# Outer products moved from GpSimd to VectorE, and key sums written in blocks of 32 rows

## The diff under test

VectorE makes the outer products, between the addition of a group and its multiplication by the receptance: the product of the next group. GpSimd keeps the gathers and the low halves of weights. The rows of values are requested at later steps, since their buffers come free at another time. The two values of a group are now 8 apart (q and q + 8) in place of neighbours. The key sum of a value writes only 32 rows of the bank: four values in turn add into one block of 32 rows, and the two values of a group go to different blocks. The rows of the bank are thus ordered by value and then head in place of head and then value; the gate's weights and bias are permuted to match, and the copy after the transposes puts the features back into their order.

```diff
@@ load_values
-                src = v_dram.rearrange("(c h q j) t -> c q h j t", c=C2, h=HC, q=K // VQ)[c, q]
+                src = v_dram.rearrange("(c h j q) t -> c q h j t", c=C2, h=HC, q=K // VQ)[c, q]
...
-                    if s == max(0, 3 * n // 2 - 6):
+                    if s == max(0, (3 * (n - VR) + 2) // 2):
                         load_values(n)
@@ gpsimd
-            def outer(n):
-                c, q = GROUPS[n]
-                pool.wait_ge(unit_out, unit_end["k"])
-                pool.wait_ge(v_rep_in[n % VR], 16 * HC * (n // VR + 1))
-                if n >= 2:
-                    pool.wait_ge(scanned, 2 * VQ * (n - 1))
-                pool.tensor_tensor(holds_wait[:, 4 + n:5 + n], eps[:, 0:1], eps[:, 0:1], ALU.add)
-                pool.tensor_tensor(kv[:, n % 2], k[:, c].rearrange("p (o t) -> p o t", o=1).broadcast_to([P, VQ, T]),
-                                   v_rep[:, n % VR], ALU.mult).then_inc(kv_made, 1)
...
-            outer(0)
             for s in range(STEPS + 2):
-                for n in range(1, NG):
-                    if s == max(0, 3 * n // 2 - 3):
-                        outer(n)
@@ vector
+            def outer(n):
+                if n >= NG:
+                    return
+                c, q = GROUPS[n]
+                dve.wait_ge(v_rep_in[n % VR], 16 * HC * (n // VR + 1))
+                if n >= 2:
+                    dve.wait_ge(scanned, 2 * VQ * (n - 1))
+                dve.tensor_tensor(kv[:, n % 2], k[:, c].rearrange("p (o t) -> p o t", o=1).broadcast_to([P, VQ, T]),
+                                  v_rep[:, n % VR], ALU.mult).then_inc(kv_made, 1)
...
                     sum_ways(n)
+                    outer(n + 1)
                     weigh(n)
...
+            dve.wait_ge(mixer_in, 16 * 6)
+            dve.tensor_scalar(gate_b[:], gate_b[:], 0.5, None, ALU.mult).then_inc(vec_ready, 1)
             rank_scores()
...
-            dve.tensor_copy(key_sum[:], key_sum_in[:]).then_inc(key_sum_made, 1)
+            own.add(dve.memset(key_sum[:], 0.0))
+            own.settle()
+            dve.tensor_copy(key_sum[:, KEPT:KEPT + HC].rearrange("p (h o) -> p h o", o=1),
+                            key_sum_in[:, K - 1:K - 1 + P].rearrange("p (h v) -> p h v", v=K)[:, :, 0:1]).then_inc(key_sum_made, 1)
             dve.wait_ge(unit_out, unit_end["g"])
             own.settle()
+            outer(0)
@@ scalar
-                    act.activation(scanned_kv[:, 2 * D * h:2 * D * (h + 1)], bank[7][:], ACT.Copy, scale=0.5)\
+                    act.activation(scanned_kv[:, 2 * D * h:2 * D * (h + 1)].rearrange("p (m h v) -> p m h v", h=HC, v=K),
+                                   bank[7][:].rearrange("p (m v h) -> p m h v", h=HC, v=K), ACT.Copy, scale=0.5)\
                        .then_inc(yt_out, 1)
@@ tensor
                 for j in range(VQ):
-                    value = q * VQ + j
-                    ins = pe.matmul(bank[7][:], key_sum[:, K - 1 - value:K - 1 - value + P], fwd[:, n % 2, j],
-                                    start=value == 0, stop=value == K - 1)
+                    rows, at = divmod(q + j * (K // VQ), 4)
+                    ins = pe.matmul(bank[7][32 * rows:32 * rows + 32], key_sum[:, KEPT - HC * at:KEPT - HC * at + 32],
+                                    fwd[:, n % 2, j], start=at == 0, stop=at == 3)
                 ins.then_inc(y_ps, 1)
```

More of the change, by code:

```diff
@@ L185, in layer_zero @@
         key_sum_in = sb("key_sum_in", [P, P + K - 1], F16)
-        key_sum = sb("key_sum", [P, P + K - 1])
+        KEPT = 3 * HC
+        key_sum = sb("key_sum", [P, KEPT + HC + KEPT])
+        gate_b = sb("gate_b", [P, C2])
         eps = sb("eps", [P, TT])
@@ L252, in layer_zero @@
                    "tw": dec_w1, "decay": dec_w2.rearrange("p (o n) -> p o n", o=1), "maa": maa_w1}
+        by_value = dict(h=HC, v=K)
+        split_to = dict(weight_halves)
+        split_to["gate"] = tuple(x.rearrange("p c (o v h) -> p (c o) v h", **by_value) for x in weight_halves["gate"])
+        weights["gate"] = weights["gate"].rearrange("p c (o h v) -> p (c o) v h", **by_value)
         NX = len(xf)
@@ L320, in _ @@
             sp.dma_start(mix_w[0:32, 4, :], a["maa_w2"][4]).then_inc(mixer_in, 16)
+            sp.dma_start(gate_b[:],
+                         a["c_vecs"].rearrange("(h v) n c -> v h n c", v=K)[:, :, 9]).then_inc(mixer_in, 16)
             sp.dma_start(proj_w[:, 0], a["gate_w"]).then_inc(weight_in["gate"], 16)
@@ L448, in low_weight @@
                 pool.wait_ge(weight_h_made, SPLIT.index(what) + 1)
-                high, low = weight_halves[what]
+                high, low = split_to[what]
                 pool.tensor_tensor(low, weights[what], high, ALU.subtract).then_inc(weight_l_made, 1)
@@ L545, in _ @@
             dve.tensor_scalar(vecs[:, 1, :], vecs[:, 1, :], -1.0, None, ALU.add).then_inc(vec_ready, 1)
-            dve.tensor_scalar(vecs[:, 9, :], vecs[:, 9, :], 0.5, None, ALU.mult).then_inc(vec_ready, 1)
             dve.wait_ge(rstd_made, 1)
-            dve.wait_ge(vec_ready, 3)
+            dve.wait_ge(vec_ready, 2)
             own.settle()
@@ L827, in high_weight @@
                 act.wait_ge(weight_in[what], 16)
-                act.activation(weight_halves[what][0], weights[what], ACT.Copy).then_inc(weight_h_made, 1)
+                act.activation(split_to[what][0], weights[what], ACT.Copy).then_inc(weight_h_made, 1)
             def high_mixed(i):
@@ L874, in unit @@
                 if what == "gate":
-                    ins = act.activation(gate[:, c], ps, ACT.Tanh, bias=vecs[:, 9, c:c + 1], scale=0.5)
+                    ins = act.activation(gate[:, c], ps, ACT.Tanh, bias=gate_b[:, c:c + 1], scale=0.5)
                 elif what == "tw":
@@ L1128, in _ @@
             count_chosen()
-            pe.wait_ge(mixer_in, 16 * 5)
+            pe.wait_ge(mixer_in, 16 * 6)
             pe.wait_ge(t5_out, 2)
```

## The computation

```python
def fwd_step(S, inp):
    rt, kt, vt, wt = inp
    S = jnp.exp(wt)[..., None] * S + kt[..., None] * vt[..., None, :]
    return (S, jnp.einsum('bhk,bhkv->bhv', rt, S))
...
def bwd_step(S, inp):
    rt, kt, vt, wt = inp
    y = jnp.einsum('bhk,bhkv->bhv', rt, S)
    S = jnp.exp(wt)[..., None] * (S + kt[..., None] * vt[..., None, :])
    return (S, y)
...
y = (y_f + y_b).transpose(1, 0, 2, 3).reshape(B, T, D)
y = y * jax.nn.sigmoid(dx @ gate_w + gate_b)
# then a normalization per head, times g, times Wo
```

## Where the time went without the edit

| What | Value |
|---|---|
| Time, median of 3 runs (lowest to highest) | 440.4 us (439.97 to 442.43) |
| Profiled execution: its own time, and span of its slowest core | 443.09 us, 441.4 us |
| Spans of the 8 cores | 425.2 to 441.4 us |
| Busy: TensorE, VectorE, ScalarE, GpSimd | 377.1, 291.9, 154.8, 127.7 us |
| Key sums, line 1094: TensorE | 37.3 us in 64 matmul passes |
| Outer products, line 501: GpSimd | 39.4 us in 16 instructions |
| Up products, line 1048: TensorE idle before them, until weights landed | 9.3 us (page), 21.0 us with the weight loads' records |

### One profiled run, no edit

The page is one execution under the profiler, slowest core; times in us unless marked ns, Lnnn a source line. Parts: engine busy times, 40 slices in busy tenths (PEclk is TensorE's granted clock), DMA queues, the critical chain, the costliest instruction groups (busy, mean ns, idle before and its releaser), DMA issues. The chain is left out here.

```text
span 441.4 us, 5461 instructions; the slowest of 8 cores (425.2 to 441.4 us)
## 1 busy us (share of the span) xinstructions
PE 377.1 (85%) x1928; PEld 228.9 (52%) x1928; DVE 291.9 (66%) x423; ACT 154.8 (35%) x302; POOL 127.7 (29%) x112
## 2 busy tenths in 40 slices
PE   1757778799999995999899789239999999999997
PEld 1422236465666662666565467116444444867666
DVE  4879259999999998699745053466988335247012
ACT  1443362111212111202124353026456556174860
POOL 3466453233334345254408420623000000030000
PEclk9996699888888886788888899758999999999999
DMA  7994787699699549870795993200000000000001
GB/s 178 263 301 176 145 216 208 203 268 242 123 290 299 91 94 248 221 255 27 236 322 164 322 332 88 87 20 0 1 0 1 2 0 2 1 0 0 4 1 49
DMA packets 22107, 60.48 MB, mean 137 GB/s; under 512 B 6256, under 2 KB 12944, under 8 KB 20032
## 3 DMA queue, kind: packets, MB, share of 16 engines
q1 hardware_dynamic: 18864, 42.09, 35.9%
q0 software_dynamic: 2784, 17.70, 12.9%
q10 hardware_dynamic: 432, 0.34, 0.3%
HBM read 54.08 MB, written 6.03 MB: 136 GB/s over the span
## 5 line engine op out<-in xcount | busy, mean ns | idle before, releaser
L1048 PE MATMUL b_bank<-b_up_w,b_xgT 128*128 128x384 f32 (+2 forms) x300 | 92.7, 464 | 9.8 <-DMA b_up_w<-in_ffn_up,b_weight_row 9.3
L1048 PEld LDWEIGHTS b_bank<-b_up_w,b_xgT 128*128 128x128 f32 x300 | 61.1, 217 | 44.3 <-issue 21.2
L1074 PE MATMUL b_bank<-b_down_w,b_work 128*128 128x256 f32 x180 | 54.6, 437 | 0.3
L840 ACT ACTIVATE b_work<-b_bank 128x384 f32<-128x384 f32 (+1 forms) x30 | 13.9, 464 | 99.6 <-PE b_bank L1048 99.6
L696 DVE TENSOR_TENSOR_SCAN b_fwd<-consts,b_kv 128x512 f32<-128x512 f32 x32 | 40.1, 1253 | 3.5 <-ACT b_g L885 3.5
L1094 PE MATMUL b_bank<-b_fwd,b_key_sum 128*128 128x512 f32 x64 | 37.3, 714 | 3.9 <-DVE b_fwd L709 3.9
L1629 ACT ACTIVATE b_prob<-b_bank 128x384 f32<-128x384 f32 (+1 forms) x72 | 35.4, 541 | 14.5 <-PE b_bank L1811 14.3
L1074 PEld LDWEIGHTS b_bank<-b_down_w,b_work 128*128 128x128 f32 x180 | 34.7, 213 | 10.4 <-issue 6.1
L709 DVE TENSOR_TENSOR b_fwd<-b_fwd,consts 128x1024 f32<-128x1024 f32 x16 | 39.5, 2471 | 0.6
L501 POOL TENSOR_TENSOR b_kv<-consts,b_v_rep 128x1024 f32<-128x1024 f32 x16 | 39.4, 2461 | 0.0
L698 DVE TENSOR_TENSOR_SCAN b_bwd<-b_kv,consts 128x511 f32<-128x511 f32 x32 | 38.2, 1193 | 0.0
(11 more groups left out here) (255 smaller groups left out, 582.1 us busy)
## 6 DMA issues: line engine op xcount, KB each, us to landing
b_up_w<-in_ffn_up SPq DMA_DIRECT2D x8, 1408.0 KB, 9.9
b_v_rep<-scratch_v SPq DMA_DIRECT2D x128, 64.0 KB, 3.5
b_down_w<-in_ffn_down SPq DMA_DIRECT2D x8, 768.0 KB, 11.9
b_v_rep<-in_ffn_up SPq DMA_DIRECT2D x4, 768.0 KB, 13.1
scratch_xg<-b_zeros SPq DMA_DIRECT2D x1, 1920.0 KB, 14.3
b_xg<-scratch_xg SPq DMA_DIRECT2D x15, 128.0 KB, 3.6
scratch_yg<-b_work SPq DMA_DIRECT2D x15, 128.0 KB
ffn<-in_ffn_down SPq DMA_DIRECT2D x1, 1536.0 KB, 15.8
```

Source lines behind the costliest of these rows:

```text
L1048: ins = pe.matmul(ps[:, to:to + size], xgT[:, j % 2, c], up_w[:, j % NW, c, first:first + size], start=c == 0, stop=c == C2 - 1)
L1074: ins = pe.matmul(bank[6][:, 0:D], hidT[0:size, j % 2, m], down_w[0:size, j % NW, m], start=m == 0, stop=m == HT0 - 1)
```

## On the chip

New time over old: 0.963, so faster.

The changed kernel takes 424.1 us (median of 4 runs, 422.47 to 428.39); before took 440.8 us beside it. The ratio is 0.963 (95% interval 0.956 to 0.971), that is 16.7 us less.

A forecast was written before the change was run, and what follows sets the result against it. VectorE and TensorE were taken to bound the expert loop together; with both relieved, VectorE sets the pace and saves about 13 us, taken as 12 for weight-load waits, giving 428.5 us, range 420 to 437.

The forecast's parts named there:

- VectorE: In the expert loop's groups, VectorE's cost falls from 9.4 to 8.5 us; sixteen groups save about 13 us.
- Relief counts only if it reaches both engines: In the expert loop, about 65 to 270 us, TensorE and VectorE run out together, so both must be relieved.
- The key sum's new time: On TensorE, a group's key sum falls from 2.28 us to 1.1 to 1.2 with two row blocks in turn.
- what it saves: The key sums on TensorE save about 1.1 us per group.
- its worth: The shorter key sums take some 17 us in all off TensorE, part of it hidden behind VectorE.
- weight loads already make TensorE wait now and then: In the expert loop, weight loads might not keep up with TensorE; the saving was taken as 12 us, not about 13.
- The rival, late rows of values: Value rows land late for VectorE; over 1.5 us waiting in 13 groups gives about 447 us; chance of slower 0.06.

## Afterwards

### Why the forecast held in size and missed in part of its reasons

The forecast was 428.5 us, range 420 to 437, with a saving of 12 us; 424.1 us were measured, a saving of 16.7 us.

**The main cause.** GpSimd's outer products now run on VectorE. With that alone, and the key sums untouched, the kernel took 414.9 and 416.3 us beside 443.3 us, about 28 us less. It acts in two ways. VectorE's own work in the stretch of the groups (from its first instruction of a group to the start of its last multiplication) fell from 154.8 to 139.2 us, because its additions and multiplications no longer stand still while GpSimd multiplies. And its idle time there fell from 12.4 to 2.1 us, because the gathers of expert weights no longer stand behind outer products in GpSimd's stream: on one core the first one issues at 128 us in place of 162. With the whole change kept, and GpSimd merely made to wait where the products had stood, 5 to 9 us were lost again (432.8 against 423.8 us by the medians, ratios to the kernel before of 0.975 and 0.963). The key sums in blocks of 32 rows give nothing: alone they took 444.7 us beside 443.3, ratio 1.002, and with the outer products moved and the values of a group neighbours, the stretch of the groups is 141.3 us with either form of the key sums. The order of values that goes with the blocks, the two of a group 8 apart in place of neighbours, costs 5 to 7 us by the medians.

**VectorE: right.** The forecast took 9.4 us per group down to 8.5, some 13 us in 16 groups, by reading the same multiplication at 1.22 us with GpSimd idle and at twice that on average. Addition, outer product and multiplication came out at a median of 1.22 us each (single additions still took 3.5), and VectorE's busy time fell by 15.6 us, a little more than forecast; on one core its scans too took 3.9 us less (81.0 to 77.1). The Trainium skill, "SBUF — State Buffer", section "SBUF: two separate sides", says that VectorE, with two inputs in SBUF as here, and GpSimd share a port pair that the one that starts first takes for its whole instruction while the other blocks; the trace agrees: a VectorE multiplication that began beside a GpSimd product of 2.40 us took 3.46 us, and ended 1.1 us after the product did (kernel before, core 2; start, us, engine, line):

```profile
102.34 2.40 POOL L501 TENSOR_TENSOR b_kv<-consts,b_v_rep 128x1024 f32<-128x1024 f32 x1
102.37 3.46 DVE L709 TENSOR_TENSOR b_fwd<-b_fwd,consts 128x1024 f32<-128x1024 f32 x1
```

**"Relief counts only if it reaches both engines": wrong.** That step came from a window of 20 us in which TensorE and VectorE were both full. It was read on a core with a granted clock of 0.81. In the same window of the same execution core 4, at 1.00, has VectorE busy for 19.90 us as well, but TensorE for 17.25; and on core 5, at 0.94 in the groups, TensorE was busy for 140.5 of their 166.1 us. With the outer products alone moved, TensorE was busy for 136.1 of 140.6 us and VectorE for 139.2: nearly full is not yet the limit.

**The key sum's new time: right; what it saves: too high; its worth: none.** A group's key sum, four passes read at 2.28 us, was to take 1.1 to 1.2 us once its two values go to different blocks of 32 rows. It took 1.05, where two values of one block take 1.90. But the 2.28 us belong to a clock of 0.81; at 1.00 the old form takes 1.88, so the saving is some 0.8 us per group and not 1.1. The Trainium skill, "TensorEngine Tiling (Array Packing)", section Tiling Modes, says that separate column tiles of 32 run in parallel; the trace agrees with that 1.05 against 1.90. All this takes 13 us of TensorE's busy time off (30.5 to 17.7 us), but on a path that VectorE sets.

**The step that was left out: GpSimd's stream.** The forecast said that weight loads already make TensorE wait now and then, and took a microsecond off the saving for it. It did not ask what else stands in the stream the product leaves, so it put the gain of earlier gathers at nothing. TensorE's waits for gathered weights fell from 4.2 to 19.4 us by core to 1.2 to 5.8. (The 21.0 us of such waiting in the table of the kernel before add the idle time of the matmuls, 9.3, to that of the weight loads ahead of them, 11.8, which is largely the same time.) Moving the gathers three steps forward in the old kernel, nothing else, gave a ratio of 0.992: 15 us off the stretch of the groups, some 7 us of it given back in the tail, where ScalarE waited up to 13 or 14 us at a time for the second layer's weights. Why that wait, at most 7.8 us in the kernel before, grew stays open.

**The rival, late rows of values: it came, small, and not from the later requests alone.** The forecast saw it in the later requests, at 1.5 us in each of 13 groups. In the changed kernel seven of eight cores wait once to three times, 1.0 to 8.8 us in all. But with the same late requests and neighbouring values no core waits at all. Nor did any core wait for rows when the values were 8 apart but requested early, with the products still on GpSimd (444.7 us); earlier requests in the changed kernel were not run. The order is what the change could have done without: values 8 apart turn each run of 4 KB into two of 2 KB, which makes 128 loads x 16 partitions = 2048 more packets (22107 to 24155 measured, with the products alone moved) and raises that queue's share of the DMA engines' time from 37.3 to 40.3%. In the two profiles of the whole change the cores wait 3.0 and 5.8 us on average, and the stretch of the groups is 3.4 and 5.9 us longer than with neighbouring values. With neighbouring values put back, the whole change takes 417.1 us in place of 423.8 (ratios 0.940 and 0.963, which would make it 10 us); with the values 8 apart, the moved outer products alone take 421.4 in place of about 415.6. The overlap on TensorE was bought with it.

So the moved products save 28 us and the order of values takes 5 to 7 back; 1 to 2 us more, within the spread of the runs, stand between the moved products alone (414.9 and 416.3 us) and the whole change with neighbouring values (417.1). Beside these runs the whole change saved 19.6 us (443.4 to 423.8), in the first comparison 16.7. The forecast of 12 us came near the sum by leaving out one gain and one cost, which is luck: VectorE's share of it was reasoned, their near balance was not.

### What to carry to other kernels

When an operation leaves an engine, look at what stands behind it in that engine's own stream: gathers or loads that issue earlier can be worth a good part of what moving the operation brings (here 10 us of idle time beside 15.6 us of VectorE's work). Halving an engine's work in a step gained nothing here, where another engine set the pace; take each half of a change alone before crediting it. And a layout chosen for one engine can be paid for by whoever moves the data: look at the lengths of the runs that the new order makes.

### What the runs showed of the hardware

- A one-core reading of a busy window can mislead when that core's granted clock is low. Between 110 and 130 us of one execution a core at 0.81 had TensorE busy for all 20 us, a core at 1.00 for 17.25, with VectorE busy for 19.90 on both.
- Two matmuls that write different blocks of 32 rows overlap although each shows as two passes: four passes in 1.05 us, against 1.90 into one block, at a granted clock of 1.00.
- 2048 runs of 4 KB split in two, at the same 60.48 MB, cost 5 to 7 us of some 416 by the medians, by waits that fall on one to three groups of a core: on seven of eight cores in the whole change, on four with the outer products alone moved.
